# The last tile's third and fourth store, cut into DMAs of 112, 4, 4, 4 and 4 partitions

### What does this kernel compute?

```python
# feature_emb: (2048, 32, 64) f32; W: (496, 64, 64) f32; PAIRS = combinations(range(32), 2)
v_i = feature_emb[:, idx_i, :]
v_j = feature_emb[:, idx_j, :]
proj = jnp.einsum('bpd,ped->bpe', v_i, W)
return proj * v_j                        # (2048, 496, 64) f32, 260 MB
```

### What does the change do?

In the last tile (`last`), for chunks 2 and 3, counted from 0, one store of 128 partitions becomes five stores, of partitions 0 to 111, 112 to 115, 116 to 119, 120 to 123 and 124 to 127. All are issued one after the other by SyncE at the place of the one before, and each adds 16 to the chunk's semaphore, so that the last wait asks for 64 more on these two semaphores.

```diff
+LAST_PARTS = [112, 4, 4, 4, 4]
+LAST_CUT = [2, 3]
...
-                    sp.dma_start(out_rows[s, :, cols(chunk_first[c], chunk_pairs[c])],
-                                 out_chunk[:, slot(b, c), cols(0, chunk_pairs[c])]).then_inc(stored[b][c], 16)
+                    row = 0
+                    for n in LAST_PARTS if last and c in LAST_CUT else [P]:
+                        sp.dma_start(out_rows[s, row:row + n, cols(chunk_first[c], chunk_pairs[c])],
+                                     out_chunk[row:row + n, slot(b, c), cols(0, chunk_pairs[c])]).then_inc(stored[b][c], 16)
+                        row += n
...
-            for own in stored:
-                for done in own:
-                    sp.wait_ge(done, 16 * TILES // 2)
+            for b in range(2):
+                for c in range(CHUNKS):
+                    cut = len(LAST_PARTS) - 1 if b == 1 and c in LAST_CUT else 0
+                    sp.wait_ge(stored[b][c], 16 * (TILES // 2 + cut))
```

### What does the profiler show before the change?

One profiled execution on the slowest core, in us unless ns is written; L12 is line 12 of the kernel. 1 busy time (PEld: TensorE's weight loads), 2 busy tenths in 40 slices (PEclk: granted clock), 3 DMA queues, 4 the chain that ended last, 5 costly groups with the idle time before them and its releaser, 6 DMA issues.

```text
span 683.1 us, 7354 instructions
## 1 busy us (share of the span) xinstructions
PE 546.3 (80%) x2784; PEld 288.2 (42%) x2784; DVE 445.1 (65%) x720; ACT 180.3 (26%) x193; POOL 337.0 (49%) x166
## 2 busy tenths in 40 slices
PE   6968879888896988878787796977868787887860
PEld 3543435445453544434344343433434444444430
DVE  2858568676666757577676675857577676675860
ACT  2312413232241322413232231322413223131310
POOL 1735727345372645727345362645726346363640
PEclk9989999999998999999999999999999999999985
DMA  8999999999999999999999999999999999999994
GB/s 330 409 432 424 441 425 434 430 422 430 428 426 433 424 429 421 438 427 426 432 429 424 421 434 431 424 432 424 432 416 428 427 415 428 400 431 430 393 428 190
DMA packets 19101, 285.13 MB, mean 417 GB/s; under 512 B 2128, under 2 KB 2128, under 8 KB 4880
## 3 DMA queue, kind: packets, MB, share of 16 engines
q1 hardware_dynamic: 19088, 284.96, 98.6%
HBM read 24.90 MB, written 260.05 MB: 417 GB/s over the span
## 4 chain that ended last, share of the span: by engine, by line
DMA 64%; PE 19%; POOL 6%; DVE 5%; ACT 2%; issue 1%; DVEq 0%; POOLq 0%; SPq 0%; ACTq 0%
DMA out_dram<-out_chunk 63%; PE proj L243 17%; POOL out_chunk L309 6%; DVE out_chunk L344 4%; ACT out_chunk L280 2%; PE turned L219 2%; DVE out_chunk L341 1%; DMA v<-emb_dram 1%; ACT s_turned L272 0%; DVEq L105 0%; POOLq L319 0%; SPq L191 0%; ACTq L278 0%; DVEq L337 0%; DVEq L351 0%
## 5 line engine op out<-in xcount | busy, mean ns | idle before, releaser
L243 PE MATMUL proj<-w_turned,s_turned 64*128 64x448 f32 (+4 forms) x2528 | 514.8, 540 | 111.5 <-DVE out_chunk L344 109.7
L309 POOL TENSOR_TENSOR out_chunk<-out_chunk,v 128x896 f32<-128x896 f32 (+2 forms) x160 | 336.3, 2112 | 319.8 <-ACT out_chunk L280 319.8
L344 DVE TENSOR_TENSOR out_chunk<-proj,v 128x896 f32<-128x896 f32 (+5 forms) x464 | 418.8, 926 | 44.1 <-PE proj L243 43.1
L243 PEld LDWEIGHTS proj<-w_turned,s_turned 64*128 64x128 f32 x2528 | 260.1, 196 | 349.5 <-DVE out_chunk L344 229.3
L280 ACT COPY out_chunk<-proj 128x896 f32<-128x896 f32 (+2 forms) x160 | 146.6, 916 | 414.0 <-PE proj L243 223.7
L341 DVE TENSOR_TENSOR out_chunk<-proj,v 128x64 f32<-128x64 f32 x256 | 56.1, 219 | 175.0 <-DMA out_dram<-out_chunk 140.6
L272 ACT COPY s_turned<-turned 128x1024 f32<-128x1024 f32 x32 | 32.4, 1012 | 60.1 <-PE turned L219 60.1
L219 PE MATMUL turned<-identity,v 128*128 128x128 f32 x256 | 35.8, 284 | 5.1 <-DMA v<-emb_dram 5.1
L219 PEld LDWEIGHTS turned<-identity,v 128*128 128x128 f32 x256 | 28.1, 143 | 25.1 <-issue 25.1
L272 ACT ACT_TABLE_LOAD x1 | 1.3, 1283 | 0.7 <-PEq L361 0.7
L301 POOL TENSOR_SCALAR_AFFINE_SELECT identity<-identity 128x128 f32<-128x128 f32 x1 | 0.3, 292 | 0.2 <-POOL identity L299 0.2
## 6 DMA issues: line engine op xcount, KB each, us to landing
out_dram<-out_chunk SPq DMA_DIRECT2D x16, 3520.0 KB, 20.9
out_dram<-out_chunk SPq DMA_DIRECT2D x16, 3008.0 KB, 19.9
out_dram<-out_chunk SPq DMA_DIRECT2D x16, 2784.0 KB, 20.7
out_dram<-out_chunk SPq DMA_DIRECT2D x16, 2496.0 KB, 21.6
out_dram<-out_chunk SPq DMA_DIRECT2D x16, 2112.0 KB, 19.5
out_dram<-out_chunk SPq DMA_DIRECT2D x16, 1952.0 KB, 21.6
v<-emb_dram SPq DMA_DIRECT2D x15, 1024.0 KB, 21.4
w_turned<-w_dram SPq DMA_DIRECT2D x11, 512.0 KB, 11.5
```

What stands on the lines that cost most here:

```text
L243: last = pe.matmul(proj[:, t % UNITS, half, cols(at + skip, n - skip)], s_turned[rows, m // TURNED, m % TURNED, :], w_turned[rows, cols(w_ ...
L309: nc.gpsimd.tensor_tensor(product(b, t, m, j, n), product(b, t, m, j, n), fields(b, j, n), ALU.mult).then_inc(relief_ready, 1)
L344: last = nc.vector.tensor_tensor(product(b, t, m, j + lead, n - lead), proj[:, t % UNITS, :, cols(at + lead, n - lead)], fields(b, j + lea ...
```

### How long did it take before?

| | us |
|---|---|
| median of 3 runs | 687.01 (686.86 to 687.67) |
| profiled execution, its own time | 684.94 |
| profiled execution, span | 683.1 |

### What happened to the run time?

Slower: a run takes 1.6% more time than it did.

The kernel takes 698.12 us with the change (median of 6 runs, 695.99 to 699.64), against 686.93 us in the same sessions: ratio 1.0158, 95% interval 1.0142 to 1.0173. The profiled execution took 695.99 us, its span is 694.2 us.

A forecast was written before the change was run, and what follows sets the result against it. The prediction took the stores, with one late DMA engine, to bound the end: 687.0 - 1.65 = 685.35 us, extra issues and pieces hidden. The range, its limits not given in the text, covers the milder half of port sharing.

The forecast's parts named there:

- Where the kernel is bound: End of the last tile: stores set the end; one DMA engine drains some 9 us behind the other fifteen.
- A store of 112 partitions takes one row from the late engine, 1.6 to 1.75 us: Third and fourth chunk: 7 rows per engine instead of 8, 43 KB less at 25 to 27 GB/s.
- The pieces of four partitions use four engines, always the same: Sixteen leftover rows per store: a guess, 3 rows more per chunk on those engines, 129 KB, about 4.9 us.
- Those four end near 678 us, ahead of the late one: Engines with the pieces: 673.2 + 4.9 = 678 us, late engine about 681 us, if it isn't one of them.
- the way to the other side: Four neighbouring partitions share one SBUF port: quarter rate 702 us, half rate 689 us; chance one in three.
- The issues cost 0.33 us each and hide: SyncE: eight extra issues, 2.7 us in all, hidden in its wait of up to 6.4 us for VectorE.

### Why was the prediction wrong?

It said 685.4 us, 1.65 less than before; the kernel takes 698.12 us, 11.2 us more than before. The main cause is that the cut changes which partitions, and so which rows of the output, the sixteen DMA engines move at the same moment. With stores over 128 partitions the engines ran side by side at 0.90 us for a row of the third chunk and about 430 GB/s together. After the cut, engines slow each other: 41 of that chunk's 128 rows took over 1.3 times as long, up to 5.06 us. Cutting these stores into two halves of 64 partitions, with nothing small and every engine loaded as before, showed it at its plainest: rows of 1.84 us, 232 to 254 GB/s, 701.71 us.

- **Where the kernel is bound: right.** Stores set the end, and one engine drains last. Before, fifteen engines landed the last chunk between 673.6 and 675.4 us and one, the late engine, at 682.7; the forecast had read "some 9 us" off the falling rate.
- **"A store of 112 partitions takes one row from the late engine, 1.6 to 1.75 us": the step that failed first.** It priced a row at the rate of a store whose partitions divide otherwise. With the 112-partition stores alone, and 16 partitions of two chunks not stored at all, the kernel took 694.89 us, 8.0 us more than before in place of 1.65 less: the late engine took 15.8 us for seven rows of each chunk, where eight of each had taken it 13.2. The engines stayed busy but moved 320 to 333 GB/s (before 416 to 417). It reached back to the chunk ahead: that store, unchanged, took 21.86 us from issue to landing (18.73 before), and its last rows on the late engine up to 3.44 us (1.05 to 1.10 before), while other engines were already in the next chunk.
- **"The pieces of four partitions use four engines, always the same": borne out.** With the change the third chunk's semaphore has 36 increments instead of 16: for each piece one as soon as it is issued and four as the rows land. That fits the Trainium skill, DMA: Bandwidth & Descriptors, section on why a DMA increments its semaphore by 16: the engines that a DMA uses post one each, the issuing queue the rest at once. That they are always the same four is borne out by the run with the pieces added to whole stores: four engines landed the fifth chunk 6 us and more behind the other twelve, and rows followed engine by engine put all the pieces on them.
- **"Those four end near 678 us, ahead of the late one": failed.** It priced their eight rows at 0.9 and 0.75 us, 6.5 us in all. With whole stores and the pieces written once more, the kernel took 699.43 us, 12.5 more than before, and the eight rows took these engines 14.9 to 19.3 us, the longest row 6.72. That four neighbouring partitions slow each other is the way to the other side that the forecast had named, with 13 us (half of the rate) to 26 (a quarter), 689 to 702 us and one chance in three. That 698.12 lies in there is partly luck: only the pieces were thought of, not the store over 112. With partitions 112, 116, 120 and 124 together in a piece instead of four neighbours the change took 692.71 us, 5.4 less, at the same count, bytes and load.
- **"The issues cost 0.33 us each and hide": wrong in size, right in that the count alone costs nothing.** They took up to 4.64 us with the change, and the twelve from the third chunk on 21.5 us together in place of 1.3 for four. Ten small DMAs of 256 bytes per partition beside whole stores took 1.1 us each to issue, put the fifth chunk's store off by 5 us, and left the time at 687.05 us. Long holds came where rows were slow and a chunk went in several DMAs; the 112-partition stores alone, with slow rows too, were issued in 0.35 us each. The engines that ended last with the change had no gap over 0.2 us between their rows from the third chunk on, so the holds idled other engines, not these.

The parts don't add up, 8.0 and 12.5 us alone against 11.2 together. The records suggest why: with the 112-partition stores alone one engine still lands last, with the pieces alone it is four others, and the end is the later of the two, not their sum. In the change both kinds are late: rows followed engine by engine put the engine that was late before at 686.6 us for the fifth chunk, and the four with the pieces at 680.2, 682.0, 687.2 and 688.7 (all others by 680.8). Mending the pieces alone does not save the change: 112 and 16 partitions in place of 112 and four pieces took 697.39 us, and spread pieces 692.71.

What stays open: whether the engines meet in SBUF's ports or on the way into memory, since a cut changes the order of rows at both ends. The Trainium skill, SBUF — State Buffer, section on the DMA port swizzle, speaks for the ports: it has four neighbours such as partitions 112 to 115 share one port. The 14.9 to 19.3 us of the pieces agree with it, without ruling out the other. Also open are why one engine is late at all, though its lag grows through the whole run and is not a matter of the last tile alone (0.1 us behind the next one at 116 us, 2.6 at 281, 5.1 at 445, 7.2 at 665); and what holds an issue, as a version that issues the pieces from another queue was not tried.

### What carries over to other kernels?

A DMA's price per row holds for its own division of partitions: before taking rows off one engine, ask which partitions all the engines will then read together, and price the row from a store cut like that. If one engine drains late, shortening all rows alike leaves each engine its partitions: stores that left the last pair of a chunk to DMAs of their own kept rows at 0.89 us. Whether that can gain time was not tried. Cutting stores by partition also delayed the transfer queued ahead of them (18.73 to 21.86 us).

### What did the runs show of the hardware?

- In the same windows of the last tile, with all engines busy, stores over 112 of 128 partitions moved 320 to 333 GB/s, over 128 416 to 417, and two over 64 each 232 to 233.
- Four engines reading four neighbouring partitions, beside other engines' stores, took up to 6.72 us for a row that took 0.90 us otherwise.
- Issuing a DMA can hold SyncE: 0.33 us as a rule, 1.0 to 1.3 us for each of ten small ones in a row, and up to 5.26 us with slow rows and several DMAs to a chunk (two, 112 and 16 partitions).
- One of sixteen engines trailed the others by 7 us at the end of a kernel that stores without a pause, and rows at the end took it no longer than the others (0.63 us in the last chunk); the lag had grown from 0.1 us at 116 us of the run.
